# Four-stage layer stack on one core: plain stores of the last sums, and a new order of the side work that opens the ternary FFN

**Profiler page.** How to read it: one execution, slowest core, us unless ns; L and a number is a source line. 1 busy time by engine, 2 the same in 40 slices (tenths; PEclk the granted TensorE clock), 3 DMA queues, 4 the chain that set the end, 5 groups by cost and what they waited for, 6 DMA issues and landing times. The chain is left out here.

```text
span 951.3 us, 14035 instructions
## 1 busy us (share of the span) xinstructions
PE 789.5 (83%) x4693; PEld 384.7 (40%) x4731; DVE 809.8 (85%) x1257; ACT 693.8 (73%) x1165; POOL 320.8 (34%) x514
## 2 busy tenths in 40 slices
PE   7303077888999999998887999999999999999744
PEld 3102064555666666665632333333333333322222
DVE  5889996889999999999575888888888888999785
ACT  3869778556887887877735777777777777777765
POOL 6153300010543443343235333333343334333324
PEclk9755598989999999999887999999999999999969
DMA  8402240000011011011950322333333332000078
GB/s 312 185 1 93 84 177 0 1 1 1 1 34 34 1 35 34 1 34 35 125 75 23 55 43 43 43 43 43 44 43 44 44 43 43 2 1 2 2 220 134
DMA packets 49527, 51.90 MB, mean 55 GB/s; under 512 B 7600, under 2 KB 38320, under 8 KB 48944
## 3 DMA queue, kind: packets, MB, share of 16 engines
q1 hardware_dynamic: 44080, 46.42, 21.8%
q0 software_dynamic: 5376, 4.59, 3.2%
HBM read 34.34 MB, written 16.25 MB: 53 GB/s over the span
## 5 line engine op out<-in xcount | busy, mean ns | idle before, releaser
L1538 DVE TENSOR_REDUCE mem<-ps 128x2 f32<-128x1024 f32 x256 | 305.5, 1221 | 57.0 <-PE ps L930 52.9
L658 ACT ACTIVATE mem<-ps 128x512 f32<-128x512 f32 x512 | 281.1, 610 | 90.5 <-PE ps L909 87.4
L909 PE MATMUL ps<-mem 99*128 99x512 bf16 x512 | 180.5, 387 | 8.7 <-ACT mem L658 4.6
L930 PE MATMUL ps<-mem 96*128 96x512 bf16 x512 | 156.1, 386 | 4.6 <-DVE mem L1538 4.3
L950 PE MATMUL ps<-mem 128*32 128x512 f32 x1024 | 136.3, 605 | 0.0
L909 PEld LDWEIGHTS ps<-mem 99*128 99x128 bf16 x512 | 48.9, 97 | 175.2 <-ACT mem L658 115.7
L1451 DVE TENSOR_TENSOR mem<-mem 128x1024 f32<-128x1024 f32 x64 | 77.9, 1218 | 0.4
L1452 DVE TENSOR_TENSOR mem<-mem 128x1024 f32<-128x1024 f32 x64 | 77.9, 1217 | 0.0
L878 PE MATMUL ps<-mem 128*128 128x128 f32 x512 | 73.3, 287 | 3.6 <-ACT mem L609 3.6
L867 PE MATMUL ps<-mem 128*128 128x512 bf16 x253 | 67.0, 387 | 5.9 <-DVE mem L1516 5.7
L862 PE MATMUL ps<-mem 128*128 128x512 bf16 x238 | 64.1, 389 | 7.0 <-ACT mem L604 6.0
(11 more groups left out here) (245 smaller groups left out, 1338.9 us busy)
## 6 DMA issues: line engine op xcount, KB each, us to landing
mem<-q_parts SPq DMA_DIRECT2D x96, 128.0 KB, 4.3
q_parts<-mem SPq DMA_DIRECT2D x24, 256.0 KB, 2.9
mem<-in_x SPq DMA_DIRECT2D x4, 1024.0 KB, 10.7
mem<-in_L_ffn_w_gate SPq DMA_DIRECT2D x4, 1024.0 KB, 14.4
mem<-in_L_ffn_w_up SPq DMA_DIRECT2D x4, 1024.0 KB, 6.7
mem<-in_L_ffn_w_down SPq DMA_DIRECT2D x4, 1024.0 KB, 6.6
out<-mem SPq DMA_DIRECT2D x16, 256.0 KB, 3.1
out<-mem POOLq DMA_DIRECT2D x16, 256.0 KB, 3.9
```

The lines of the kernel that those rows point to most:

```text
L658: act.activation(PT[:, g % 2 * TB + n // G, n % G, :], ST[:, BANKS[n], :], ACT.Exp, scale=HD ** -0.5).then_inc(e_ok, 1)
L909: pe.matmul(ST[:, BANKS[n], :], KS[0:ROWS, d, k, t * P:(t + 1) * P], QS[0:ROWS, d, G * k + j, :], start=True, stop=True).then_inc(st_ps, 1)
L930: ins = pe.matmul(SM[half(u, c)][:, h, :], QS[0:KROWS, d, G * k + 2 * (c % 2) + h, t * P:(t + 1) * P], KS[0:KROWS, d, k, :], start=True, s ...
L1538: v.tensor_reduce(MX[:, g % 2, 2 * (c % 2):2 * (c % 2) + 2, c // 2:c // 2 + 1], SM[half(u, c)], AX.X, ALU.max, negate=True).then_inc(mx_ok, 1)
```

**Timings so far.**

| | before |
|---|---|
| median of three runs (lowest to highest) | 951.35 us (950.1 to 953.25) |
| the profiled execution's own time, its span | 953.18 us, 951.3 us |
| busy: PE, DVE, ACT, POOL | 789.5, 809.8, 693.8, 320.8 us |
| plain store of x, issue to landing (median, x16) | 3.1 us |
| accumulating store, issue to landing (median, x16) | 3.9 us |

**Reference program.**

```python
x = x + graph(ctx, layernorm(x))      # (1-g)*layernorm(x) + g*(A + A.T)/2, A = sigmoid(sim) on each row's top 153 of 512
x = x + ffn(layernorm(x))             # below
x = x + attention(layernorm(x), ctx, ctx)   # 32 query heads, 8 key/value heads, head size 16
x = x + fp8_mm(layernorm(x), weight)  # one scale for all of x, one for weight, e4m3 values, product rounded to bf16

def ffn(x):                           # x (4, 512, 512), inner size 2048
    gate, up = bitlinear(x, w_gate), bitlinear(x, w_up)
    return h_bitlinear(silu(gate) * up, w_down)

bitlinear(x, w) = act_quant(x) @ weight_quant(w).T
h_bitlinear(x, w) = act_quant(hadamard(x)) @ weight_quant(w).T
act_quant: x * 128 / max|row|, rounded and clipped to [-128, 127], scaled back
weight_quant: s = mean|w|; clip(round(w / s), -1, 1) * s
```

**Patch.** In the last stage, stores of x for batches 0 to 2 move from its beginning into the attention, one row tile per head group from the fifth on. The last three tiles no longer go through the accumulating transfer: DVE adds x and the product on chip, and SP stores the sum plainly; the very last tile is multiplied, copied, added and stored in two halves of 256 columns. PE multiplies tile 14 before it transposes tile 15.

In the FFN opening, PE forms all four graph sums of batch 0 before it transposes the second weight; ACT, no longer DVE, evacuates the first four groups of that weight. DVE rounds tile 0 before it adds batch 1's sums. The third weight's last two magnitude passes, scale, rounding and signs move into steps 0 and 1, its transposes and evacuation (now all by ACT) into step 2, and its column sums into step 3. The batch 2 and 3 graph sums are formed in steps 0 and 1.

```diff
...
         m["ZR"] = w.take([P], parts=TB * G)
+        m["out"], m["x_out"] = out, stack.enter_context(nc.semaphore("x_stored"))
         m["ld"] = [stack.enter_context(nc.semaphore(f"stacks_loaded_{n}")) for n in range(4)]
...
+
+DIRECT = 3
+
+
+def store_rows(sp, m, i):
+
+    sp.dma_start(m["out"][i // TB, (i % TB) * P:(i % TB + 1) * P, :], m["X"][:, i, :]).then_inc(m["x_out"], 16)
...
-        return k < NW or k >= 2 * NW and k % 2 == 1
+        return k < NW + 4 or k >= 2 * NW
...
-        return HA if t == 0 else HB if t == 1 else H0[:, t % 2, :, :]
+        return HA if t in (0, 2) else HB if t == 1 else H0[:, t % 2, :, :]
+
+    def zt(t):
+
+        return Z0 if t == 0 else ZT
...
-        return ps[:, 4 + (k % 4 if k < 2 * NW else (k - 2 * NW) % 3), :]
+        return ps[:, 4 + k % (4 if k < 2 * NW else 2), :]
...
     YC, HQ = early.take([4, 512]), early.take([4, 512])
+    Z0 = HQ[:, 0:2, :].rearrange("p n (a b) -> p n a b", a=4)
     assert early.at <= a.at
...
                     load_stacks(sp, m, g // 2, b)
+                if head and g >= TB and b:
+                    sp.wait_ge(add_ok, KV * b)
+                    store_rows(sp, m, (b - 1) * TB + g - TB)
             units(sp, step)
...
             ternary(1, (2, 3))
+            evacuate(1, range(4))
             act.wait_ge(ab, 1)
-            magnitudes(2, (0,))
             deviations(0)
-            magnitudes(2, (1, 2, 3))
+            magnitudes(2, (0, 1))
...
                 if (i, c) == (0, 0):
+                    magnitudes(2, (2, 3))
+                elif (i, c) == (0, 1):
                     deviations(1)
+                elif (i, c) == (0, 2):
                     act.wait_ge(ws_ok, 3)
-                elif (i, c) == (0, 1):
-                    weight_rounded(2, (0, 1))
-                elif (i, c) == (0, 2):
+                    weight_rounded(2, (0,))
+                elif (i, c) == (0, 3):
+                    weight_rounded(2, (1,))
+                elif (i, c) == (1, 0):
                     weight_rounded(2, (2, 3))
-                elif (i, c) == (0, 3):
+                elif (i, c) == (1, 1):
                     weight_signs((0, 1))
-                elif (i, c) == (1, 0):
+                elif (i, c) == (1, 2):
                     weight_signs((2, 3))
-                elif (i, c) == (1, 1):
+                elif (i, c) == (1, 3):
                     deviations(2)
-                elif i == 1:
-                    evacuate(2, (2 * c - 3,))
-                    if c == 3:
-                        evacuate(2, (5, 7))
-                elif (i, c) == (2, 1):
-                    deviations(3)
+                elif i == 2:
+                    if c == 2:
+                        deviations(3)
+                    evacuate(2, (2 * c, 2 * c + 1))
...
                         act.wait_ge(zt_ps, 4 * (i - 2) + c + 1)
-                        act.activation(ZT[:, c % 2, :, :], TBk.rearrange("p (a b) -> p a b", a=4), ACT.Copy).then_inc(zt_ok, 1)
+                        act.activation(zt(i - 2)[:, c % 2, :, :], TBk.rearrange("p (a b) -> p a b", a=4), ACT.Copy).then_inc(zt_ok, 1)
                     if quant and c == 0:
...
                         act.activation(XNT, TC.rearrange("p (a b) -> p a b", a=KT), ACT.Copy).then_inc(nt_ok, 1)
-                    if i < 3:
+                    if i < 4:
                         between(i, c)
...
                         pe.wait_ge(tern, 4 * n + (2 + at // 2 if n < 2 else 4))
-                    if k >= 2 * NW + 3:
-                        evacuated(pe, k - 3)
+                    if k >= 2 * NW + 2:
+                        evacuated(pe, k - 2)
                     elif k >= 4:
...
             total(1)
-            graph(0, (0, 1))
+            graph(0)
             turned(1, range(4))
-            graph(0, (2, 3))
+            graph(1, (0,))
             turned(1, range(4, 8))
-            graph(1)
+            graph(1, (1, 2, 3))
             pe.wait_ge(late, 32)
...
                     ins.then_inc(xt_ps, 1)
-                if i == 0:
-                    total(2)
-                if i == 2:
-                    evacuated(pe, 2 * NW + 2)
-                    evacuated(pe, 2 * NW + 5)
+                if i == 3:
+                    evacuated(pe, 3 * NW - 1)
                 if trans:
...
                         for q in range(4):
-                            ins = pe.matmul(Y[:, c % 2, q * P:(q + 1) * P], ZT[:, c % 2, q, :], m["HAD"], start=True, stop=True)
+                            ins = pe.matmul(Y[:, c % 2, q * P:(q + 1) * P], zt(i - 2)[:, c % 2, q, :], m["HAD"], start=True, stop=True)
                         ins.then_inc(y_ps, 1)
...
                         rows(0, 0, 0, c)
-                    if i < 2:
-                        graph(2 + i, (c,))
-                    if i == 1 and c >= 2:
-                        turned(2, ((0, 1, 2), (3, 4))[c - 2])
-                if i == 1:
-                    turned(2, (5, 6, 7))
-                if i == 2:
-                    evacuated(pe, 3 * NW - 2)
-                    evacuated(pe, 3 * NW - 1)
-                    for q in range(IT):
-                        ins = pe.matmul(Dn, ONESB, m["WDT"][:, q, :], start=q == 0, stop=q == IT - 1)
-                    ins.then_inc(cs_ps, 1)
+                    if (i, c) == (0, 1):
+                        total(2)
+                    for t in {(0, 1): (8,), (0, 3): (9,), (1, 0): (10,), (1, 1): (11,), (1, 2): (12, 13), (1, 3): (14, 15)}.get((i, c), ()):
+                        graph(t // TB, (t % TB,))
+                    if i == 2:
+                        turned(2, (2 * c, 2 * c + 1))
+                    if (i, c) == (3, 1):
+                        evacuated(pe, 3 * NW - 2)
+                        for q in range(IT):
+                            ins = pe.matmul(Dn, ONESB, m["WDT"][:, q, :], start=q == 0, stop=q == IT - 1)
+                        ins.then_inc(cs_ps, 1)
             def scores(u, g, b, n):
...
-                if i == 0:
-                    if c == 0:
-                        weight_scale(2)
-                    else:
-                        add_rows((2 * TB + c - 1,))
-                    if c == 2:
-                        deviation(1)
-                elif i == 1:
-                    add_rows((2 * TB + 3 + c,))
-                    if c == 0:
-                        row_stats(2)
-                    if c == 2:
-                        deviation(2)
-                        evacuate(2, (0,))
-                    if c == 3:
-                        evacuate(2, (2,))
-                        add_rows((NT - 1,))
-                        evacuate(2, (4, 6))
-                elif c == 0:
+                if (i, c) == (0, 2):
+                    weight_scale(2)
+                    deviation(1)
+                elif (i, c) == (0, 3):
+                    add_rows((8,))
+                elif (i, c) == (1, 0):
+                    add_rows((9,))
+                elif (i, c) == (1, 1):
+                    add_rows((10,))
+                elif (i, c) == (1, 2):
+                    add_rows((11,))
+                    row_stats(2)
+                    add_rows((12,))
+                elif (i, c) == (1, 3):
+                    add_rows((13, 14, 15))
+                elif (i, c) == (2, 0):
+                    deviation(2)
                     row_stats(3)
-                elif c == 2:
+                elif (i, c) == (2, 3):
                     deviation(3)
-                elif c == 3:
                     settle(1, slice(TB, NT))
+                elif (i, c) == (3, 3):
+                    v.wait_ge(cs_ps, 1)
+                    v.tensor_copy(CSUM, Dn)
+                    v.drain()
+                    v.tensor_tensor(CSUM[P // 2:P, :], Dn[P // 2:P, :], CSUM[P // 2:P, :], ALU.subtract).then_inc(cs_ok, 1)
...
             masked(3)
-            evacuate(1, range(4))
             add_rows(range(TB))
...
             evacuate(1, range(4, 8))
-            add_rows(range(TB, 2 * TB))
             deviation(0)
...
                     inner_scale(i - 3)
-                if i == 3:
-                    v.wait_ge(cs_ps, 1)
-                    v.tensor_copy(CSUM, Dn)
-                    v.drain()
-                    v.tensor_tensor(CSUM[P // 2:P, :], Dn[P // 2:P, :], CSUM[P // 2:P, :], ALU.subtract).then_inc(cs_ok, 1)
                 if sums:
...
                             v.drain()
-                    if i < 3:
+                    if i < 4:
                         between(i, c)
...
             rounded()
+            add_rows(range(TB, 2 * TB))
             row_stats(1)
...
     OB = a.take([4, D], BF16)
+    OS = a.take([DIRECT, D])
     AM, SC, BI = (a.take([NT]) for _ in range(3))
...
     names = ("row_amax", "amax_in_rows", "scales_ready", "scaled", "rounded", "rounded_transposed_ps", "rounded_transposed",
-             "product_ps", "product_bf16", "x_stored")
-    (am_ok, ax_ps, sc_ok, y_ok, r_ok, yt_ps, yt_ok, o_ps, o_ok, x_out) = (sem(n) for n in names)
```

(44 more changed lines are left out.)

**After the run.** New time over old: 0.9962, so close to no change.

| | before | after |
|---|---|---|
| median (15 runs each; lowest to highest) | 951.82 us (949.5 to 953.6) | 948.27 us (943.39 to 951.06) |
| ratio, 95% interval | | 0.9962 (0.9947 to 0.9977) |
| profiled execution's own time, its span | 953.18 us, 951.3 us | 950.38 us, 948.4 us |

The kernel became faster by 0.38%, 3.6 us at the median; 10 us had been forecast. The runs after spread over 7.7 us, those before over 4.1 us.

The account below looks back on a forecast made before the run. Two stretches were taken to count: the FFN opening, whose start DVE sets, and the last stage's end. From 951.35 us, 7 us for the opening and 3 us for the tail came off: about 941.5 us, range 936.5 to 946.5.

Parts of the forecast that it names:

- The tail: End of the last stage: half-tile add on DVE and plain store need about 3.5 us after the last product; 3 us saved.
- The earlier start: FFN opening: copies and batch 1's sums move out of DVE's way before tile 0's rounding; step 0 about 4 us earlier.
- the 5 us from steps 0 to 2: FFN steps 0 to 2: spreading weight passes and taking four evacuations off DVE in step 2 gains another 5 us.
- 2 us for the column sums in step 3: FFN step 3: the column sums, 3.62 us of PE, move in here and were let cost 2 us.
- the 7 us that the forecast expected of the opening: FFN opening as a whole: 4 us earlier start plus 5 us from steps 0 to 2, against 2 us for column sums.
- The way to slower: Steps 0 to 2: ACT becomes the limit, DVE and PE starve, opening loses 8 us; 956 us, slower given 0.04.

**Why the prediction was half right.**

**Main cause.** The kernel gained 3.6 us, and the last stage alone accounts for it: with the new stores and the new last stage, but the old opening, it took 947.59 us against 951.66 (ratio 0.9958, interval 0.9942 to 0.9973); with the new opening but the old last stage 952.32 us (ratio 0.9996, interval 0.9978 to 1.0013). In the traces the last stage shrank from 46.0 to 42.5 us.

**The tail was right.** The forecast gave it 3 us, from a half-tile add on DVE and a plain store in place of an accumulating transfer. From ACT's last product to the end it was 6.2 us before and 2.9 us after, where 3.5 had been estimated. The transfers show it: from 930 us to the end, issues to `out` by queue, times, KB each and median us to landing, before and then after:

```profile
out<-mem POOLq DMA_DIRECT2D x10, 256.0 KB, 4.0
```

```profile
out<-mem POOLq DMA_DIRECT2D x7, 256.0 KB, 3.9
out<-mem SPq DMA_DIRECT2D x2, 256.0 KB, 2.4
out<-mem SPq DMA_DIRECT2D x2, 128.0 KB, 2.0
```

By the Trainium skill, "DMA: Bandwidth & Descriptors", section "SWDGE vs HWDGE vs iDMA", a transfer that accumulates must be issued from GpSimd and a plain one can go from SP; the trace agrees, with the sum on DVE moving the last stores from the POOL queue to SP's. The time from the start of the last stage to the end of its last rounding was 36.9 us in both traces (905.31 to 942.20, 905.89 to 942.79), and to the end of ACT's last product 39.8 us before and 39.6 after. So having x stored earlier gave nothing that these traces show, the new order on PE and the halves ahead of ACT's last product gave about 0.2 us, and attention, 438.0 and 438.4 us, paid little or nothing. The rest of the gain lies behind ACT's last product; how much of it is the plain store and how much its half size, no run separates.

**The earlier start was right.** Tile 0 was to be ready about 4 us sooner; it was 4.6 us sooner.

**The step that failed: the 5 us from steps 0 to 2, and the path behind them.** The forecast gave steps 0 to 2 another 5 us from a better spread of the weight passes, took off 2 us for the column sums in step 3, and put nothing for step 4. Its terms beside the traces, in us:

| | forecast | traces |
|---|---|---|
| tile 0 earlier | 4 | 4.6 |
| gained from there to the start of step 3 | 5 | 1.1 |
| lost in step 3 | 2 | 2.9 |
| lost in step 4 | nothing | 3.0 |
| lead left at step 5 | 7 | -0.2 |

At the start of step 2 the lead was 10.2 us, but part of that was work put off. Before, the third weight's transposes and their eight evacuations (copies out of PE's result memory), four on ACT and four on DVE, stood in step 1, from 179.78 us up to the start of step 2 at 191.81. Two rows of these evacuations:

```profile
189.15 1.34 DVE L1206 COPY mem<-ps 128x1024 bf16<-128x1024 bf16 x2
189.35 1.02 ACT L514 ACTIVATE mem<-ps 128x1024 bf16<-128x1024 bf16 x1 [3.08 <-PE ps L736]
```

After, all eight stand on ACT in step 2, which runs from 181.61 to 207.15 us. Two rows of them:

```profile
200.64 1.92 ACT L531 ACTIVATE mem<-ps 128x1024 bf16<-128x1024 bf16 x2
205.32 1.94 ACT L531 ACTIVATE mem<-ps 128x1024 bf16<-128x1024 bf16 x2 [0.26 <-PE ps L755]
```

The forecast counted the four on DVE as work taken off it in step 2, where the trace before has none of them. It looked at how full DVE and ACT were in steps 0 and 1 and did not follow the moved work to where it now stands, in order, in front of a chunk:

- Step 2 took 25.5 us instead of 21.0, with ACT busy 17.1 us instead of 10.1, although the column sums (3.62 us of PE, at its end before) had left it. DVE had deviations and row statistics (2.28 and about 3.2 us) in a row ahead of one chunk's product; PE waited 3.03 us, where its longest such wait before was 2.41 us, and later a silu came late enough for DVE to wait 3.56 us. With the statistics moved one chunk later, the 3.56 us became 0.18, step 2 took 23.1 us, and the kernel 946.44. In the traces of two other kernels with step 2 as in the change (its opening with the old last stage, and the change with the copy of the column sums earlier) it took 24.1 and 24.0 us, so by these traces the statistics account for 0.9 to 2.5 us.
- Step 3 took 20.7 us instead of 17.8. The column sums now stand between its chunks. With fifteen of their sixteen products left out, in a kernel with the statistics later and the copy of the sums (next point) earlier too, step 3 fell from 21.6 to 17.3 us, the kernel only from 943.04 to 940.87, since step 4 then waits for DVE. For the whole time the 2 us were thus about right.
- Step 4 took 21.6 us instead of 18.6. Nothing in the forecast had this. DVE's copy of those sums was put into the last chunk of step 3, behind other DVE work, so the first down product waited 2.13 us for it and then took 5.30 instead of 3.62 us, at PE's lower clock. With the copy one chunk earlier, step 4 took 18.75 us and the kernel 946.02.

With copy and statistics both moved the kernel took 943.04 us (ratio 0.9912, interval 0.9898 to 0.9926), 5.2 us under the change and some 4.5 us under the kernel that had the new last stage alone. So more than half of the 7 us that the forecast expected of the opening is there to be had, and was lost in steps 2 and 4. Either move alone comes out about 2 us under the change, and its interval overlaps the change's; the two together do not. What stays open is how much of step 2's 25.5 us is such waiting and how much the eight weight evacuations and the statistics that now stand in it: with both moves it still took 22.9 us, 1.9 us longer than before the change.

**The way to slower** was that ACT, with more work, would limit the first steps. It was not seen in steps 0 and 1, which ended 10.2 us early. In step 2 part of it was: behind deviations and evacuations on ACT, PE waited 2.4 us for a copy and DVE 3.56 us for a silu.

**What to carry to other kernels.**

A lead at one step of a pipeline is worth only what is left of it where the pipeline becomes even, and work put off counts in it until the step that has to do it: make a table of step starts in both traces, and follow every moved operation to its new place, in front of which chunk it stands and which engine waits for its result. A small result that another engine will wait for (here a copy of 1.4 us) belongs as early on its engine as its input allows, not where it fits by amount of work. At the end of a kernel, adding on chip and storing plainly beats an accumulating transfer where the last tile has nothing to hide it.

**What the runs showed of the hardware.**

- A short wait of PE can cost more than itself. After the same 2.13 us wait the sixteen products of step 4 took 5.30 us in the traces of the change and of its opening alone, and 3.61 us in the trace with the statistics later; without the wait, with the copy of the column sums earlier, 3.62 us. In the two steps with 5.30 us the granted clock averaged 0.92 of the full 2.4 GHz, in the other two 1.00, so part of the former ran at the lower level, 1.2 GHz. After the wait of 3.0 us in step 2 four products took 1.89 us in the trace of the change and 1.04 us in the traces of its opening alone and of the copy of the column sums earlier. By the Trainium skill, "TensorE: Matmul & The Clock Gate", section "What's actually happening", the throttled state is the default and activity releases it; the trace agrees in that the fall came behind a wait, and the trace with 3.61 us shows that the same wait need not bring it.
- The spread from run to run came with the opening. Over 15 runs of the change the fastest, 943.39 us, had a mean granted clock of 0.933, and the slowest, 951.06 us, 0.923. With the old opening and the new tail six runs lay within 1.8 us; with the new opening and the old tail twelve lay within 7.2 us; with the copy of the column sums earlier six lay within 1.9 us, with the statistics later but that copy left in place six within 6.0 us, and with both moved five within 3.5 us. So the spread was smaller where the wait for that copy was gone or the opening was the old one; that PE's clock makes it is argued from these, not shown.
